# Encoder norm sums: additions by VectorE passes in place of accumulating DMAs

**Trace summary.** The page is one execution under the profiler, slowest core; times in us unless marked ns, Lnnn a source line. Parts: engine busy times, 40 slices in busy tenths (PEclk is TensorE's granted clock), DMA queues, the critical chain, the costliest instruction groups (busy, mean ns, idle before and its releaser), DMA issues. The chain is left out here.

```text
span 3153.7 us, 34400 instructions
## 1 busy us (share of the span) xinstructions
PE 2805.9 (89%) x12152; PEld 2287.2 (73%) x12152; DVE 1881.8 (60%) x2547; ACT 1096.1 (35%) x1567; POOL 700.8 (22%) x704
## 2 busy tenths in 40 slices
PE   7998899999989799899999976999978777767788
PEld 6886678888867688678888865777756666656666
DVE  5456656653557558441123218899837999999254
ACT  3433543234334542131211112423433333333344
POOL 1112313021122221000000000111135666666100
PEclk9999999999999899999999988999989998878899
DMA  8987969887897697454333349999651111122431
GB/s 277 217 227 212 217 159 248 280 251 171 222 267 174 153 255 228 127 220 172 133 133 147 145 150 209 227 207 232 160 174 37 37 47 40 40 88 96 149 107 45
DMA packets 215268, 526.73 MB, mean 167 GB/s; under 512 B 21426, under 2 KB 89010, under 8 KB 201076
## 3 DMA queue, kind: packets, MB, share of 16 engines
q1 hardware_dynamic: 179040, 376.05, 38.0%
q0 software_dynamic: 28912, 101.01, 17.0%
q10 hardware_dynamic: 7204, 48.24, 3.7%
HBM read 372.15 MB, written 98.57 MB: 149 GB/s over the span
## 5 line engine op out<-in xcount | busy, mean ns | idle before, releaser
L51 PE MATMUL enc_acc<-enc_b_hi,enc_w_hi 128*128 128x512 f32 x1792 | 705.2, 394 | 44.1 <-DVE enc_block L582 23.1
L52 PE MATMUL enc_acc<-enc_b_lo,enc_w_hi 128*128 128x512 f32 x1792 | 701.4, 391 | 0.0
L53 PE MATMUL enc_acc<-enc_b_hi,enc_w_lo 128*128 128x512 f32 x1792 | 701.1, 391 | 0.0
L564 DVE TENSOR_TENSOR enc_w_lo<-enc_w_raw,enc_w_hi 128x1024 fp32r<-128x1024 f32 x224 | 297.0, 1326 | 429.6 <-ACT enc_w_hi L446 429.6
L446 ACT ACTIVATE enc_w_hi<-enc_w_raw 128x1024 fp32r<-128x1024 f32 x224 | 236.6, 1057 | 616.7 <-PE enc_acc L53 469.0
L51 PEld LDWEIGHTS enc_acc<-enc_b_hi,enc_w_hi 128*128 128x128 f32 x1792 | 339.2, 189 | 121.0 <-issue 45.6
L52 PEld LDWEIGHTS enc_acc<-enc_b_lo,enc_w_hi 128*128 128x128 f32 x1792 | 339.4, 189 | 71.1 <-issue 1.0
L53 PEld LDWEIGHTS enc_acc<-enc_b_hi,enc_w_lo 128*128 128x128 f32 x1792 | 339.0, 189 | 70.8
L51 PE MATMUL sup_bank<-sup_w_hi,sup_a_hi 128*128 128x512 f32 x512 | 220.1, 430 | 115.6 <-POOL sup_a_lo L1351 93.3
L51 PE MATMUL proj_acc<-proj_s_hi,proj_w_hi 128*128 128x512 f32 x512 | 200.2, 391 | 19.9 <-DVE proj_s_lo L800 19.4
L416 POOL DMA_DIRECT2D enc_w_raw<-in_w_enc x88 | 77.4, 895 | 631.8 <-DMA enc_w_raw<-in_w_enc 629.0
(11 more groups left out here) (189 smaller groups left out, 5053.4 us busy)
## 6 DMA issues: line engine op xcount, KB each, us to landing
enc_w_raw<-in_w_enc SPq DMA_DIRECT2D x296, 512.0 KB, 6.0
enc_block<-enc_block POOLq DMA_DIRECT2D x104, 512.0 KB, 10.8
enc_w_raw<-in_w_enc POOLq DMA_DIRECT2D x88, 512.0 KB, 7.7
qkv<-proj_stage_d SPq DMA_DIRECT2D x32, 1024.0 KB, 3.9
attn_kk<-qkv SPq DMA_DIRECT2D x64, 512.0 KB, 16.8
qkv<-proj_stage_a ACTq DMA_DIRECT2D x24, 1024.0 KB, 3.9
proj_s_raw<-s SPq DMA_DIRECT2D x18, 1024.0 KB, 7.5
sup_a_raw<-attn SPq DMA_DIRECT2D x68, 256.0 KB, 3.2
```

The lines of the kernel that those rows point to most:

```text
L51: nc.tensor.matmul(out, ah, bh, start=first, stop=False)
L52: nc.tensor.matmul(out, ah, bl, start=False, stop=False)
L53: return nc.tensor.matmul(out, al, bh, start=False, stop=last)
L564: nc.vector.tensor_tensor(w_lo[:, n % WS], in_slot(raw_index(g, p, i)), w_hi[:, n % WS].bitcast(F32), ALU.subtract).then_inc(w_lo_done, 1)
```

**Starting point.**

- median of 3 runs: 3157.28 us (3154.75 to 3157.66)
- the profiled execution, its own time / span: 3155.54 / 3153.7 us
- granted TensorE clock, mean: 0.948
- encoders in the span: from 0 to about 1336 us
- busy in the span: PE, DVE, ACT, POOL: 89%, 60%, 35%, 22%

**Computes.**

```python
def _ln(x, g, b):
    m = x.mean(-1, keepdims=True)
    v = ((x - m) ** 2).mean(-1, keepdims=True)
    return (x - m) / jnp.sqrt(v + 1e-05) * g + b

def enc(W1, b1, g, be, W2, b2):
    h = jax.nn.gelu(_ln(x @ W1.T + b1, g, be), approximate=False)
    return (h @ W2.T + b2).reshape(Bsz, N, D)
sr = enc(er_W1, er_b1, er_g1, er_be1, er_W2, er_b2)
si = enc(ei_W1, ei_b1, ei_g1, ei_be1, ei_W2, ei_b2)
...
```

**Change tried.** All seven additions of tiles and all seven of squares of every norm are made by VectorE as tensor_tensor passes over 128x1024 elements (`late_stats`), counted by one semaphore, `late_added`. `BY_DMA`, how many of the seven tiles of each half are still added by DMA, is (0, 0), so GpSimd issues none of them. ScalarE waits, before it writes a square over an older one, for VectorE's addition of that older one, and the statistics matmuls wait for all 14 passes. A few tiles move to other items: in half 0 tile 5 from item 1 to item 2 of M6; in half 1 tile 3 from item 2 to 3, and tiles 4 and 5 both to item 4 and tiles 6 and 7 both to item 6 of M2.

```diff
--- before.py
+++ after.py
@@ -87,6 +87,7 @@
         raw_added = [sem(f"raw_added{i}") for i in range(ADDS)]
         b_added = [sem(f"b_added{i}") for i in range(4)]
         tile_added = [sem(f"tile_added{i}") for i in range(2)]
+        late_added = sem("late_added")
         c_landed, const_set = sem("c_landed"), sem("const_set")
         w_sum, w_hi_done, w_lo_done = sem("w_sum"), sem("w_hi_done"), sem("w_lo_done")
         b_sum, b_hi_done, b_lo_done = sem("b_sum"), sem("b_hi_done"), sem("b_lo_done")
@@ -203,10 +204,17 @@
         STATS = [[("C21", 0), ("C21", 1), ("C21", 2), ("C21", 3), ("C11", 0), ("C11", 1), ("C11", 2), ("C11", 3)],
                  [("C12", 0), ("C22", 0), ("C12", 1), ("C22", 1), ("C12", 2), ("C22", 2), ("C12", 3), ("C22", 3)]]
 
-        STATS_AT = [{(0, M7, 3): (0,), (0, M7, 4): (1,), (0, M7, 5): (2,), (0, M7, 7): (3,), (0, M6, 0): (4,), (0, M6, 1): (5,),
+        STATS_AT = [{(0, M7, 3): (0,), (0, M7, 4): (1,), (0, M7, 5): (2,), (0, M7, 7): (3,), (0, M6, 0): (4,), (0, M6, 2): (5,),
                      (0, M6, 4): (6,), (0, M6, 6): (7,)},
-                    {(0, M3, 7): (0,), (1, M2, 0): (1,), (1, M2, 1): (2,), (1, M2, 2): (3,), (1, M2, 4): (4,), (1, M2, 5): (5,),
-                     (1, M2, 6): (6,), (1, M2, 7): (7,)}]
+                    {(0, M3, 7): (0,), (1, M2, 0): (1,), (1, M2, 1): (2,), (1, M2, 3): (3,), (1, M2, 4): (4, 5), (1, M2, 6): (6, 7)}]
+        BY_DMA = (0, 0)
+
+        def dma_adds(n):
+
+            return n // 2 * sum(BY_DMA) + n % 2 * BY_DMA[0]
+
+        def vector_adds(n):
+            return 14 * n - 2 * dma_adds(n)
 
         STAT_MM = [(0, M6, 7), (1, M2, 7)]
         ROOT_AT = [(0, M3, 1), (1, M4, 1)]
@@ -388,16 +396,16 @@
 
                 acc, acc2, sq, _, _ = norm_temps(g, half)
                 n = norm_number(g, half)
-                if not j:
+                if not j or j > BY_DMA[half]:
                     return
                 if j == 1:
                     pool.wait_ge(sq_done, 9 * n + 2)
                 else:
-                    pool.wait_ge(tile_added[0], 16 * (7 * n + j - 1))
+                    pool.wait_ge(tile_added[0], 16 * (dma_adds(n) + j - 1))
                 final(g, half, j)
                 nc.gpsimd.dma_start(acc, two(g, *STATS[half][j]), accum_op=ALU.add).then_inc(tile_added[0], 16)
                 if j > 1:
-                    pool.wait_ge(tile_added[1], 16 * (7 * n + j - 1))
+                    pool.wait_ge(tile_added[1], 16 * (dma_adds(n) + j - 1))
                 pool.wait_ge(sq_done, 9 * n + j + 2)
                 nc.gpsimd.dma_start(acc2, sq[j % 2], accum_op=ALU.add).then_inc(tile_added[1], 16)
 
@@ -497,8 +505,10 @@
                         for k in range(4):
                             act.wait_ge(b_added[k], 16 * additions_b(g, M7))
                     nc.scalar.activation(acc, two(g, name, kp), ACT.Copy).then_inc(sq_done, 1)
+                elif j - 2 > BY_DMA[half]:
+                    act.wait_ge(late_added, vector_adds(n) + 2 * (j - 2 - BY_DMA[half]))
                 elif j > 2:
-                    act.wait_ge(tile_added[1], 16 * (7 * n + j - 2))
+                    act.wait_ge(tile_added[1], 16 * (dma_adds(n) + j - 2))
                 nc.scalar.activation(sq[j % 2] if j else acc2, two(g, name, kp), ACT.Square).then_inc(sq_done, 1)
 
             def means(g, half):
@@ -581,6 +591,25 @@
                     c = quad(g, name)[:, 4 * fg + f, :]
                     nc.vector.tensor_tensor(c, c, banks[fg][f][:], op).then_inc(ev_dve, 1)
 
+            def late_stats(g, half, j):
+
+                acc, acc2, sq, _, _ = norm_temps(g, half)
+                n = norm_number(g, half)
+                if not j or j <= BY_DMA[half]:
+                    return
+                if BY_DMA[half] and j == BY_DMA[half] + 1:
+                    for which in range(2):
+                        dve.wait_ge(tile_added[which], 16 * dma_adds(n + 1))
+                name, kp = STATS[half][j]
+                p = {"C21": M4, "C11": M7, "C12": M3, "C22": M3}[name]
+                dve.wait_ge(ev_dve, dves(g, p, kp // 2, kp % 2 * 2 + 1))
+                done = vector_adds(n) + 2 * (j - 1 - BY_DMA[half])
+                dve.wait_ge(sq_done, 9 * n + j + 2)
+                if done:
+                    dve.wait_ge(late_added, done)
+                nc.vector.tensor_tensor(acc, acc, two(g, name, kp), ALU.add).then_inc(late_added, 1)
+                nc.vector.tensor_tensor(acc2, acc2, sq[j % 2], ALU.add).then_inc(late_added, 1)
+
             def variance(g, half):
                 n = norm_number(g, half)
                 _, _, _, _, var = norm_temps(g, half)
@@ -622,6 +651,9 @@
                 if g == GEMMS:
                     continue
                 for half in range(2):
+                    for first, js in relative(g, p, i, STATS_AT[half]):
+                        for j in js:
+                            late_stats(first, half, j)
                     for first, _ in relative(g, p, i, {ROOT_AT[half]: 0}):
                         variance(first, half)
                         inverse(first, half)
@@ -635,8 +667,7 @@
             def statistics(g, half):
                 n = norm_number(g, half)
                 acc, acc2, _, _, _ = norm_temps(g, half)
-                for which in range(2):
-                    pe.wait_ge(tile_added[which], 16 * 7 * (n + 1))
+                pe.wait_ge(late_added, vector_adds(n + 1))
                 for which, of in enumerate((acc, acc2)):
                     for k in range(2):
                         mm = nc.tensor.matmul(banks[0][which][:], ones[:], of[:, k, :], start=k == 0, stop=k == 1)
```

**Predicted.** In the encoders TensorE sets the pace wherever fed, so only its idle time counts. Gains of 31.3 us (waits), 12 (half-0 idle) and 3 (clock), less 12 for the lengthened chain, net about 34 us: 3123 us, range 3106 to 3145.

**After the run.** The kernel now needs 1.3% less time.

| | before | after |
|---|---|---|
| median | 3157.26 us (4 runs) | 3116.93 us (4 runs, 3115.25 to 3118.69) |
| span of the profiled execution | 3153.7 us | 3113.5 us |
| first matmul of the projections, from the span's start | 1347.36 us | 1312.04 us |
| mean granted TensorE clock | 0.948 | 0.955 |
| data moved | 526.73 MB | 497.36 MB |

The ratio is 0.9874, 95% interval 0.9860 to 0.9888: the change takes 40.3 us away. Of the 40.2 us between the two spans, 35.3 lie ahead of the first matmul of the projections, that is in the encoders.

What follows compares the result with a forecast made beforehand.

Steps and rivals of the forecast that it cites:

- waits for the DMA chains at the half-1 statistics: At the encoders' half-1 statistics matmuls, TensorE's waits for accumulating DMAs, 31.3 us in all, would go.
- idle in M7 and M6 of half 0: In the half-0 norm stretches, 12 of TensorE's 20.6 us of idle would come back, as the weights land earlier.
- clock: In these encoder stretches, TensorE's clock, granted at 0.90 to 0.95, would give back an estimated 3 us.
- lengthened chain at the half-1 norms: Additions waiting for ScalarE's squares in M2 would cost an estimated 6 us at each half-1 norm, 12 in all.
- VectorE has room in M7 and M6: By busy time VectorE has room: in 386 to 480 it works 52.8 of 94 us; 14 passes add 17 to 20.
- The feared turn: VectorE behind in M2 and M6 at four norms: 72 us lost against 46 saved, ending at 3183; slower given 0.09.

**Why the prediction was right, and which of its terms were not.**

**The main cause.** The accumulating DMAs loaded the DMA engines just where the encoders need two weight blocks an item (an item is 24 matmuls). The sums of half 0 run in M7 and M6, two of the seven half-size products of an encoder product; those of half 1 run in M2 of the next one. While half 0 was summed in the first encoder, the 16 DMA engines were 98% busy, a weight block of 512 KB took 9.4 us from issue to landing, and TensorE was idle 9.9 us there, and 10.5 in the second encoder. Without these DMAs the share is 55%, a block lands after 4.0 us, and the idle is nil. With half 0 alone moved to VectorE the kernel took 3128.1 us, 29.9 less than before; with half 1 alone 3148.8 us, 9.3 less. With all additions on VectorE and the 28 DMAs of half 0 put back as bare traffic, on which no sum waits, it took 3157.2 us, the time before. So these DMAs undo the gain even where no sum needs them, and three quarters of the gain are half 0's. Put back, they cost some 10 us more than half 0 alone had given, for which no run shows the reason.

They cost time in two ways, which no run separates. Besides the late loads, GpSimd waits for its DMAs, and its four subtractions for M3, which stand behind them in its queue, then run amid M6 and make VectorE's passes beside them slow. By the lengths of these passes at most 6.0 of the 20.4 us of idle before the change come from there, and at most 8.9 of the 26.2 us with the DMAs put back; the rest, the larger part, goes with the late loads.

**The sum.** It foretold 34 us less (3123 us); measured were 40.3 (3116.9 us), of which 35.3 lie in the encoders.

| term | foretold, us | in the two traces, us |
|---|---|---|
| waits for the DMA chains at the half-1 statistics | -31.3 | -31.3 |
| idle in M7 and M6 of half 0 | -12 | -20.4 (9.87 + 10.53, to 0) |
| clock | -3 | -7.7 (busy time of the same 5409 matmuls: 1252.6 before, 1245.0 after) |
| lengthened chain at the half-1 norms | +12 | +24.1 (3.47 and 2.68 before, 14.70 and 15.57 after) |
| encoders | -34 | -35.3 |

- *The waits at the half-1 statistics go: right*, all 31.3 us, and statistics matmuls wait for nothing now.
- *12 of 20.6 us come back in half 0: right in kind, too small.* The prediction read 98% busy DMA engines and late raw weights and named the cause, but took only part of the idle back. All of it went. Of the 70.0 us that it read as VectorE's waits for raw weights, 46.8 lie in the two stretches of half 0. It did not name GpSimd's subtractions, which the DMAs held back into these stretches.
- *6 us a norm for the longer chain in M2: right place, half the size.* It counted that each addition waits for a square and not how the two queues interlock: the square stood behind a gelu that waits for VectorE's own normalising pass, a ring of 11.05 us where TensorE needs 5.44 for an item. With the squares ahead of the gelus the kernel took 3105.1 us, 11.9 less, and the stalls fell from some 15 us a norm to 10. The remaining 10, the larger part, come with VectorE's passes, which then run with 0.28 us of waiting in 38.6 us; three of them, slow beside GpSimd's subtractions, take 6.5 us more than usual.
- *The clock gives 3: too small.* Behind a stall of 10.93 us the matmuls started 0.43 us apart for 5.3 us, where 0.23 is the usual: the granted clock is 0.50, that is 1.2 in place of 2.4 GHz, so a stall that goes takes more with it than its own length. Of the 7.7 us, 4.9 lie in the statistics matmuls behind the two waits of 15.33 and 15.93 us: eight of them took 5.67 and 6.37 us, at a granted clock of 0.64 and 0.57, and take 3.59 now.
- *VectorE has room in M7 and M6: right.* It is busy 79.9 of 92 us in the first encoder's stretch, and TensorE is not idle there. The feared turn, VectorE behind at all four norms with a loss of 72 us, came at half 1 alone, with 24 us.

Two terms that were too small on the good side, 8.4 and 4.7 us, and one on the bad, 12.1, nearly cancel; that the total came close is in part luck. 4.9 us of the measured gain lie behind the encoders, where nothing was changed, and have no shown cause.

**What to carry to other kernels.**

A DMA that does arithmetic is paid by every load that shares the DMA engines: look at the DMA share and the time to landing of the stage, not only at who waits for that DMA; here the half where TensorE waited for these DMAs outright gave 9.3 us net, and the half where the profile shows no wait of TensorE for them 29.9. Look also at what stands behind such a DMA in the queue of the engine that issues it: here four subtractions were held back into the stretch where they slowed VectorE. Before work is moved to an engine with idle time, follow its queue item by item: a pass that waits for another engine, whose queue in turn waits for this one, costs the ring's length and not the pass. Where an instruction does not depend on the one ahead of it in its queue (the squares behind the gelus), its place is free, and setting it first gave 11.9 us.

**What the runs showed of the hardware that was not expected.**

An accumulating DMA is much dearer for the DMA engines than a load of the same bytes. In 193 to 285 us of the kernel before, the GpSimd queue moved 9.44 MB in 52.5% of 16 engines' 92 us: 772.8 us of engine time, 42.9 us for each block of 512 KB (0.524 MB). The loads moved 15.26 MB in 45.0%, 662.4 us, 22.8 us a block. So 18 additions took more of the engines than 29 loads. These additions read SBUF and the loads device memory, but it holds for additions of weights from device memory too: in 860 to 960 us of the changed kernel they moved 1.65 MB in 10.6%, 53.9 us a block, and the loads 14.35 MB in 42.1%, 24.6 us a block.

The Trainium skill says on the page "DMA: Bandwidth & Descriptors", section "Rules for kernel authors", that DMAs issued from different engines all run on the same 16 DMA engines and interleave. The traces agree: loads issued by SyncE landed after 9.4 us beside GpSimd's additions and after 4.0 us without them.

VectorE's passes with two inputs in SBUF become slow beside GpSimd's subtractions. GpSimd in the changed kernel (start, length):

```profile
343.18 2.77 POOL L393 TENSOR_TENSOR enc_block<-enc_block 128x1024 f32<-128x1024 f32 x1
348.73 2.41 POOL L393 TENSOR_TENSOR enc_block<-enc_block 128x1024 f32<-128x1024 f32 x1 [2.78 <-ACT enc_block L533]
```

VectorE's L635 at 343.72 took 3.31 us and its L610 at 349.62 2.60 us, where 1.22 is the usual. The Trainium skill has it on the page "SBUF — State Buffer", section "Who interferes with whom": such a VectorE instruction contends with a GpSimd instruction that reads SBUF, for a read interface that both use, and the order of issue decides which of them blocks. The traces agree that they contend: in both cases GpSimd had begun first, by 0.54 and 0.89 us, and VectorE's pass ended about 1.1 us after GpSimd's. On the order they are not clear: in the second encoder a pass of VectorE that began at 979.22, 0.08 us before GpSimd's subtraction, took 3.88 us all the same.
